# Key and query stacks filled by copies of four heads, from weights laid out by dimension

### What is the reference?

```python
q_c = _ln(x) @ W_qc + b_qc                      # 100 x 512 for each batch row
kv_c = _ln(context) @ W_kvc + b_kvc             # 722 x 1024
k_c, v_c = jnp.split(kv_c, 2, axis=-1)
q_c, k_c, v_c = (a.reshape(B, -1, 16, 32).transpose(0, 2, 1, 3) for a in (q_c, k_c, v_c))
w = softmax(einsum('bhqd,bhsd->bhqs', q_c, k_c) * scale)
c_attn_out = einsum('bhqs,bhsd->bhqd', w, v_c)
```

### What was edited?

The columns of the query and key weights and their biases are permuted on the host inside each group of 128 features: instead of (head, dimension) the order is (dimension, head). The 128 partitions of a part then read as 32 dimensions by 4 heads, and one copy of 128 rows fills 32 rows of `k_stack` for four heads. `q_stack` gets the head within the group ahead of the group, so that a copy can take one or three groups of features together; the first group is copied once it alone is ready. The semaphores and indices follow. ScalarE waits for all query copies ahead of the first TS step.

```diff
--- before.py
+++ after.py
@@ -35,7 +35,7 @@
 HALF = 362
 KEYS = (slice(0, 362), slice(362, S))
 STACK = 3 * HD
-K_DMAS = 16 * 3 * HPF
+K_DMAS = 16 * 3
 ROWS = STACK + 2 * HPF
 NEVER = -30000.0
 
@@ -344,7 +344,7 @@
     mem.update(region("stack_place", NH * S, [(f"mod{m}_raw", w2k, F32) for m in range(4)], [("k_stack", [ROWS, NH, S], F32R)],
                       slot_layout(range(7, 12), "lo"), slot_layout(range(7, 12), "raw")))
     mem.update(region("qkv_place", CT * D + NH * T, [(f"w{n}_raw", w2k, F32) for n in ("q", "sk", "sv")],
-                      [("v1", [P, CT, D], F32), ("q_stack", [ROWS, NH, T], F32R)],
+                      [("v1", [P, CT, D], F32), ("q_stack", [ROWS, HPF, FC, T], F32R)],
                       slot_layout(range(12, 15), "lo"), slot_layout(range(12, 15), "raw")))
     mem.update(region("proj_place", 4096, [("wproj_raw", w2k, F32), ("wqc_raw", w2k, F32)],
                       [("k_hi_late", [P, 2, S], F32R), ("k_lo_late", [P, 2, S], F32R), ("mlp0_hi", [P, 2, D], F32R)],
@@ -394,7 +394,7 @@
     landed = {n: sem(f"landed_{n}") for n in ["x", "xt"] + CHUNKS + list(range(MC))}
     ctx0_landed, ctx1_landed = [sem(f"ctx0_{t}") for t in range(CT)], sem("ctx1")
     k_landed = [[sem(f"k_landed{b}_{f}") for f in range(FC)] for b in range(B)]
-    q_landed = [sem(f"q_landed{r}") for r in range(HPF)]
+    q_landed = [sem(f"q_landed{g}") for g in range(2)]
     out_stored = sem("out_stored")
     names = ("silu_done w_hi w_lo w_lo_pool zeroed mod_mm mod_copied mod_turned mod_added gated_x pool_set mask_done rows_set cleared "
              "st_x mv_x rstd_x_done x_normed st_c mv_c rstd_c_done ctx_normed x_turned xm_ready0 xm_ready1 "
@@ -472,6 +472,7 @@
 
         def stack_k(bt, f):
 
+
             if bt == 0:
                 sp.wait_ge(sm["mod_mm"], 4)
             else:
@@ -479,10 +480,8 @@
             hi, lo = k_parts(bt, f)
             for i, part, done in ((0, hi, "k_hi_done"), (2, hi, "k_hi_done"), (1, lo, "k_lo_done")):
                 sp.wait_ge(sm[done], NTH[("K", bt, f, 1)])
-                for r in range(HPF):
-                    sp.dma_start(k_stack[i * HD:(i + 1) * HD, HPF * f + r, :].bitcast(F32),
-                                 part[r * HD:(r + 1) * HD, :].bitcast(F32)
-                                 ).then_inc(k_landed[bt][f], 16)
+                sp.dma_start(k_stack[i * HD:(i + 1) * HD, HPF * f:HPF * f + HPF, :].bitcast(F32), part.bitcast(F32)
+                             ).then_inc(k_landed[bt][f], 16)
 
         load("ctx0")
         for step in PLAN:
@@ -496,11 +495,11 @@
                     sp.dma_start(k_stack[STACK:ROWS, HPF * f:HPF * f + HPF, :].bitcast(F32),
                                  k_stack[STACK:ROWS, 0:HPF, :].bitcast(F32)).then_inc(rows_landed, 16)
             elif step[0] == "qstack":
-                sp.wait_ge(sm["q_split"], FC)
-                for r in range(HPF):
-                    for i, part in enumerate((q_hi, q_hi, q_lo)):
-                        sp.dma_start(q_stack[i * HD:(i + 1) * HD].rearrange("d (f r) t -> d r f t", r=HPF)[:, r].bitcast(F32),
-                                     part[r * HD:(r + 1) * HD].bitcast(F32)).then_inc(q_landed[r], 16)
+                for g, (first, last) in enumerate(((0, 1), (1, FC))):
+                    for i, part, done in ((0, q_hi, "q_high"), (1, q_hi, "q_high"), (2, q_lo, "q_split")):
+                        sp.wait_ge(sm[done], last)
+                        sp.dma_start(q_stack[i * HD:(i + 1) * HD, :, first:last, :].rearrange("d r f t -> d r (f t)").bitcast(F32),
+                                     part[:, first:last, :].rearrange("p f t -> p (f t)").bitcast(F32)).then_inc(q_landed[g], 16)
             elif step[0] == "final":
                 for f in range(FC):
                     sp.wait_ge(sm["y_ready"], f + 1)
@@ -707,8 +706,8 @@
             elif kind == "M":
                 h, = arg
                 bt, head = divmod(h, NH)
-                if h < HPF:
-                    pe.wait_ge(q_landed[h], 3 * 16)
+                if h in (0, HPF):
+                    pe.wait_ge(q_landed[h // HPF], 3 * 16)
                 if h == 0:
                     pe.wait_ge(sm["q_split"], FC)
                 if h >= 2:
@@ -716,7 +715,7 @@
                 if head % HPF == 0:
                     pe.wait_ge(k_landed[bt][head // HPF], K_DMAS)
                 for half in range(2):
-                    mm = pe.matmul(bank[0:N, M_BANKS[h % 2] + half, 0:HALF], q_stack[0:STACK, head, cols(bt)],
+                    mm = pe.matmul(bank[0:N, M_BANKS[h % 2] + half, 0:HALF], q_stack[0:STACK, head % HPF, head // HPF, cols(bt)],
                                    k_stack[0:STACK, head, HALF_AT[half]:HALF_AT[half] + HALF], start=True, stop=True)
                 mm.then_inc(sm["m_mm"], 1)
             elif kind == "NT":
@@ -742,7 +741,7 @@
                     if t == 3 and (h + 2) % HPF == 0 and (h + 2) // HPF < UNITS:
                         pe.wait_ge(sm["nt_copied"], (h + 2) // HPF + 1)
                     mm = pe.matmul(bank[0:n, TS_BANK + t // 3, (t % 3) * N:(t % 3 + 1) * N],
-                                   k_stack[:, head, at_t:at_t + n], q_stack[:, head, cols(bt)], start=True, stop=True)
+                                   k_stack[:, head, at_t:at_t + n], q_stack[:, head % HPF, head // HPF, cols(bt)], start=True, stop=True)
                     if t % 3 == 2:
                         mm.then_inc(sm["ts_mm"], 1)
             elif kind == "PV":
@@ -947,10 +946,13 @@
                 u, = arg
                 bt, f = divmod(u, FC)
                 act.wait_ge(sm["nt_mm"], u + 1)
-                act.activation(q_stack[STACK:ROWS, HPF * f:HPF * f + HPF, cols(bt)],
+                act.activation(q_stack[STACK:ROWS, :, f, cols(bt)],
                                nt_rows.unsqueeze(1).to_broadcast([2 * HPF, HPF, N]), ACT.Copy).then_inc(sm["nt_copied"], 1)
             elif kind == "TS":
                 h, = arg
+                if h == 0:
+                    for landed_part in q_landed:
+                        act.wait_ge(landed_part, 3 * 16)
                 if h >= 2 * HPF:
                     act.wait_ge(sm["cpv_mm"], h // HPF - 1)
                     act.wait_ge(sm["sum_done"], h - 2 * HPF + 1)
@@ -1329,8 +1331,14 @@
         c = chunked(a)
         return [c[:, :, i:i + D] for i in range(0, c.shape[2], D)]
 
+    def by_dimension(a):
+
+        a = _np.asarray(a)
+        return a.reshape(a.shape[:-1] + (-1, HPF, HD)).swapaxes(-1, -2).reshape(a.shape)
+
     x, cond, context = _np.asarray(x), _np.asarray(cond_1024), _np.asarray(ctx_1024)
-    biases = [L0_xcond_b_mod, L0_xcond_b_qkv, L0_xcond_b_proj, L0_xcond_b_qc, L0_xcond_b_kvc,
+    w_kvc, b_kvc = _np.asarray(L0_xcond_W_kvc), _np.asarray(L0_xcond_b_kvc)
+    biases = [L0_xcond_b_mod, L0_xcond_b_qkv, L0_xcond_b_proj, by_dimension(L0_xcond_b_qc), by_dimension(b_kvc[:D]), b_kvc[D:],
               L0_xcond_b_cproj, L0_xcond_b_mlp1, L0_xcond_b_mlp2]
 
     w1 = chunked(L0_xcond_W_mlp1).reshape(P, FC, MC, P).transpose(2, 0, 1, 3).reshape(MC, P, 1, D)
@@ -1339,8 +1347,8 @@
         "bias_cols": _np.ascontiguousarray(_np.concatenate([_np.asarray(v) for v in biases]).reshape(-1, P).T),
         "ident": _np.eye(P, dtype=_np.float32),
         "w_chunks": _np.ascontiguousarray(_np.stack(
-            columns(L0_xcond_W_mod) + columns(L0_xcond_W_qkv) + columns(L0_xcond_W_proj) + columns(L0_xcond_W_qc)
-            + columns(L0_xcond_W_kvc) + columns(L0_xcond_W_cproj))),
+            columns(L0_xcond_W_mod) + columns(L0_xcond_W_qkv) + columns(L0_xcond_W_proj) + columns(by_dimension(L0_xcond_W_qc))
+            + columns(by_dimension(w_kvc[:, :D])) + columns(w_kvc[:, D:]) + columns(L0_xcond_W_cproj))),
         "w_mlp": _np.ascontiguousarray(_np.concatenate([w1, w2], axis=2)),
     }
     in_maps = []
```

### What did one profiled run look like?

The page is one execution under the profiler, slowest core; times in us unless marked ns, Lnnn a source line. Parts: engine busy times, 40 slices in busy tenths (PEclk is TensorE's granted clock), DMA queues, the critical chain, the costliest instruction groups (busy, mean ns, idle before and its releaser), DMA issues.

```text
span 271.9 us, 5501 instructions; the slowest of 8 cores (264.7 to 271.9 us)
## 1 busy us (share of the span) xinstructions
PE 238.7 (88%) x2144; PEld 213.2 (78%) x2144; DVE 154.4 (57%) x365; ACT 109.2 (40%) x238; POOL 62.0 (23%) x63
## 2 busy tenths in 40 slices
PE   0068999999999999999799899779999979899992
PEld 0057778468999998899589898658998968899992
DVE  1787120157566548532668866614467566978745
ACT  2052232063444332232136544354245238387730
POOL 0003000058000000000024433226144305574700
PEclk9997999999999999999889999965699999999999
DMA  5999999400065655205403554694980198000001
GB/s 155 294 344 339 326 317 351 149 0 2 14 149 122 94 131 138 57 0 126 132 2 83 117 131 116 132 312 86 284 331 4 43 313 347 0 0 2 0 0 60
DMA packets 13630, 38.09 MB, mean 140 GB/s; under 512 B 2822, under 2 KB 4998, under 8 KB 11790
## 3 DMA queue, kind: packets, MB, share of 16 engines
q1 hardware_dynamic: 13174, 37.64, 47.6%
q10 hardware_dynamic: 432, 0.11, 0.2%
HBM read 26.95 MB, written 0.41 MB: 101 GB/s over the span
## 4 chain that ended last, share of the span: by engine, by line
PE 70%; DVE 8%; SPq 8%; DMA 7%; ACT 3%; issue 2%; DVEq 0%
PE bank L277 10%; PE bank L744 6%; SPq L483 5%; PE bank L844 4%; PE bank L284 4%; PE bank L563 4%; PE bank L577 4%; PE bank L565 3%; PE bank L564 3%; PE bank L719 3%; DMA c_raw<-in_ctx_dram 3%; PE bank L578 3%; PE bank L579 3%; PE bank L761 3%; SPq L502 2%; DMA mlp_raw<-in_w_mlp_dram 2%
## 5 line engine op out<-in xcount | busy, mean ns | idle before, releaser
L1303 POOL TENSOR_TENSOR sums<-probs 128x300 f32<-128x300 f32 x32 | 26.9, 840 | 118.4 <-ACT probs L959 118.4
L1182 DVE TENSOR_REDUCE neg_top<-bank 100x1 f32<-100x724 f32 x32 | 28.9, 909 | 22.6 <-PE bank L719 22.4
L959 ACT ACTIVATE probs<-bank 128x300 f32<-128x300 f32 x64 | 23.8, 418 | 27.4 <-PE bank L744 25.5
L744 PEld LDWEIGHTS bank<-q_stack,k_stack 104*128 104x128 f32 x192 | 26.7, 202 | 0.7 <-issue 0.4
L744 PE MATMUL bank<-q_stack,k_stack 104*128 104x100 f32 x192 | 26.2, 277 | 0.0
L1284 POOL TENSOR_TENSOR mlp_lo<-mlp_raw,mlp_hi 128x512 fp32r<-128x512 f32 x16 | 21.6, 1373 | 10.4 <-ACT mlp_hi L866 10.4
L577 PE MATMUL bank<-c_hi,wk_hi 128*128 128x362 f32 (+1 forms) x64 | 23.4, 366 | 0.4 <-DVE k_lo L1099 0.4
L578 PE MATMUL bank<-c_lo,wk_hi 128*128 128x362 f32 (+1 forms) x64 | 21.4, 334 | 0.0
L579 PE MATMUL bank<-c_hi,wk_lo 128*128 128x362 f32 (+1 forms) x64 | 21.3, 333 | 0.0
L539 PE MATMUL bank<-identity,c_raw 128*128 128x128 f32 (+1 forms) x48 | 7.3, 310 | 15.0 <-DVE c_raw L1036 15.0
L866 ACT ACTIVATE mlp_hi<-mlp_raw 128x512 fp32r<-128x512 f32 x32 | 18.3, 618 | 5.3 <-DMA mlp_raw<-in_w_mlp_dram 5.3
(11 more groups left out here) (162 smaller groups left out, 514.5 us busy)
## 6 DMA issues: line engine op xcount, KB each, us to landing
mlp_raw<-in_w_mlp_dram SPq DMA_DIRECT2D x16, 512.0 KB, 9.4
mod_raw<-in_w_chunks_dram SPq DMA_DIRECT2D x6, 1024.0 KB, 15.1
k_stack<-k_hi SPq DMA_DIRECT2D x48, 90.2 KB, 2.2
c_raw<-in_ctx_dram SPq DMA_DIRECT2D x10, 256.0 KB, 5.7
k_stack<-k_lo SPq DMA_DIRECT2D x24, 90.2 KB, 2.2
k_stack<-k_hi_late SPq DMA_DIRECT2D x16, 90.2 KB, 5.0
wv_raw<-in_w_chunks_dram SPq DMA_DIRECT2D x1, 1024.0 KB, 10.1
wq_raw<-in_w_chunks_dram SPq DMA_DIRECT2D x1, 1024.0 KB, 18.8
```

The costliest lines, as they stand in the source:

```text
L744: mm = pe.matmul(bank[0:n, TS_BANK + t // 3, (t % 3) * N:(t % 3 + 1) * N], k_stack[:, head, at_t:at_t + n], q_stack[:, head, cols(bt)], st ...
L1182: dve.tensor_reduce(neg_top[:, h:h + 1], bank[0:N, M_BANKS[h % 2]:M_BANKS[h % 2] + 2, 0:HALF], AX.XY, ALU.max, negate=True).then_inc(sm["n ...
L1303: pool.tensor_tensor(sums[:, h % SUM_BUFFERS], p[:, 0:3, :], p[:, 3:6, :], ALU.add).then_inc(sm["sum_done"], 1)
```

### What were the times without the change?

| | us |
|---|---|
| median of 3 runs (range) | 273.62 (272.73 to 273.79) |
| the profiled execution's own time | 273.67 |
| its span on the slowest core (8 cores: 264.7 to 271.9) | 271.9 |
| TensorE matmul busy, slowest core | 238.7 (88%) |
| VectorE / ScalarE / GpSimd busy | 154.4 / 109.2 / 62.0 |
| copies into `k_stack` from key parts | 96 of 90.2 KB |
| copies into `q_stack` | 12 of 100.0 KB |

### What happened to the run time?

Run time went up by 1.9%.

| | before | after |
|---|---|---|
| median, us (range) | 273.18 (272.35 to 273.79) | 277.84 (276.19 to 279.57) |
| ratio, 95% interval | | 1.0189 (1.0135 to 1.0243) |
| span of the profiled execution, slowest core | 271.9 | 277.8 |
| spans of the 8 cores | 264.7 to 271.9 | 268.7 to 277.8 |

The change made the kernel 1.9% slower, 4.7 us; the interval lies wholly above 1. In some executions of any of these kernels the cores of one die are granted a lower clock and take some per cent longer, so kernels are compared by executions without that, and where a profile shows such cores, a core of the other die is read.

A forecast was written before the change was run, and what follows sets the result against it. TensorE sets the pace except when waiting for stack copies or, through ScalarE, a weight load. 3.1 us of ScalarE wait, 1.1 and 0.9 of copy waits and 8.6 of low clock make 13.7; 13.5 taken from 273.6: 260.0 us, range 256 to 267.

The forecast's parts named there:

- Fewer issues free the queue.: Issuing queue: nine of twelve issues leave each key group, which holds it about 2 us instead of 8.9.
- Its bytes stay, so I expect it landed 3 us earlier: Key group's copies: fewer issues but the same bytes, so the group lands 3 us earlier rather than 7.
- The load leaves earlier, so ScalarE's 4.0 us vanish.: First MLP load, behind the key group: leaves some 6 us earlier, covering ScalarE's 4.0 us standstill; 3.1 us gained.
- The waits for copies, 1.1 and 0.9 us, go.: TensorE's waits for key copies (1.1 us) and query copies (0.9 us) vanish, all on the path.
- The early key groups ... give nothing: Early key groups of the first batch row: hidden behind projections, so no gain from them.
- The low clock, 8.6 us, mostly comes back.: Behind TensorE's hole, granted clock 0.59 over 21 us: about 8.6 us lost, most of it regained.
- The way to the other side: Copies of 128 rows into 32 partitions land several us later; TensorE waits more, low clock stays: 278 us; slower 0.05.

### Why was the prediction wrong?

The forecast was 260.0 us (256 to 267), faster with a chance of 0.91; the kernel took 277.84 us against 273.18. The main cause is the slow landing of the merged key copies: a row of 2,888 bytes took 389 to 394 ns instead of 206 to 209, and the full DMA engines moved 118 GB/s. With the key copies alone cut back to twelve a group, one a head, the kernel took 270.04 us. What makes such copies slow is which partitions they write, shown by two kernels with six copies a group that differ only in the 16 partitions that a copy writes: 278.42 us and 119 GB/s with neighbouring partitions, 260.49 us and 227 GB/s with every second one. That it is the same in the changed kernel's own copies of 128 rows is inferred, as said below.

- **Fewer issues free the queue.** Right. A group's issues took 2.3 us instead of 8.9, and the load behind them left 5.7 us earlier (about 6 forecast).
- **"Its bytes stay, so I expect it landed 3 us earlier".** The step that failed. It counted bytes and issues and took the speed of the old pattern for the new one. The group begun at 143.89 us landed after 11.4 us; before, the same group took 10.5. The trace of before had the speed of the old pattern (125 GB/s at a DMA share of 0.58), but nothing in it says that it would hold.
- **The load leaves earlier, so ScalarE's 4.0 us vanish.** Failed with it: the load queued behind the slow copies and its data was used at 176.9 us instead of 177.2. ScalarE stood still for 2.6 us there instead of 4.0, but for 2.7 instead of 1.3 us at the next load, 5.3 us in both kernels. TensorE's waits for probabilities stayed at 3.6 us (3.7 before).
- **The waits for copies, 1.1 and 0.9 us, go.** Half right. The query wait is gone on every core. How much time it is worth is not isolated: the kernel with the new query stack and twelve key copies a group took 270.04 us against 271.55, ratio 0.9927, but its key rows were faster too (115 ns). The key waits grew from 1.3 to 5.3 us on the slowest cores, from 2.5 to 5.0 on average.
- **"The early key groups ... give nothing".** Wrong in sign: they cost. The part buffers are held until their copies have landed, ScalarE waited 6.3 us for them instead of 2.0, and the score steps began 2.0 us later.
- **The low clock, 8.6 us, mostly comes back.** It did not, as the waits that stand ahead of it stayed. Between 120 and 225 us the slowest core ran TensorE at 1.2 GHz, half of its full clock, for 20.5 us before and for 20.5 us after, in other places (12.8 and 12.3 us on average over the cores). With fast copies the step held: with copies to every second partition seven of the eight cores kept the full clock from 178 to 199 us (0.59 to 0.84 before), and the kernel took 260.49 us. That is nearly the time forecast for the change itself, which supports the way from early landing to full clock, but it took other copies than those forecast.
- **The way to the other side** was named: a copy of 128 rows into 32 partitions that lands later than twelve small ones, 278 us. It was the case that came, and it had been given 0.05.

How far the place of the writes explains the changed kernel itself is inferred. Its copies write all 32 partitions, four rows into each, and the trace does not say which engine carries which row. With the writes kept and the reads taken from 32 partitions instead of 128 the engines reached 197 GB/s and the kernel took 264.39 us, so the form of the writes alone is not it. Reads over all partitions alone are not it either: in the kernel with one head in a copy they ran at 115 ns a row. What is left is how 128 source rows are dealt out over 32 destinations. The Trainium skill, "DMA: Bandwidth & Descriptors", section "The descriptor swizzle", says that in a 128-partition transfer an engine gets four neighbouring partitions and four more that lie 32 further on. If the copy here is dealt out that way by its source, four neighbouring rows go to one destination partition, and the engines work first on partitions 0 to 7 and 16 to 23 and then on the rest: on 16 of the 32 at a time, in four sets of four, as many as in the slow kernel with 16 neighbouring partitions. No run here shows the engines' numbers.

The Trainium skill, "SBUF — State Buffer", section "Door 1: The DMA port swizzle", ties a transfer's rate to how many of 16 ports its partitions reach: 104 GB/s for partitions 0 to 15, 189 for 0 to 31. The runs show the same step but come out higher: 119 GB/s for 16 neighbouring partitions, 197 and 227 where a copy's writes are spread over 32. By the formula in that section of the Trainium skill every second partition of 32 reaches as many ports as all 32, and the 227 GB/s of the copies to every second partition agree with that.

What stays open: how a copy of 64 rows, read from every second partition and written to 32, is dealt out (rows at 311 to 322 ns, 271.43 us), and a gap of 2.2 us among TensorE's matmuls on the changed kernel's slowest core, for which the profile names no releaser. Such gaps are up to 0.8 us before and up to 2.2 us in the kernel with one head in a copy. In the changed kernel one of the three stretches of low clock stands behind it.

### What carries over to other kernels?

Merging small SBUF copies pays only if the merged copy lands as fast. Work out the rate from bytes over DMA share, and ask into which partitions neighbouring rows go: sixteen neighbouring partitions took the DMA engines to 119 GB/s here, every second of 32 to 227. With four rows to a partition the merged copy cost 1.9% and copies to 16 neighbouring partitions 2.5%, while copies to every second partition gained 4.4%. And a copy that nobody waits for still holds its source buffer: count its landing time against the next writer of that buffer.

### What did the runs show of the hardware?

- Reads can limit as well. Twelve copies that read 32 neighbouring partitions took 206 to 209 ns a row; the same twelve writes at the same pace of issue, read from every fourth partition, took 115 to 116 ns.
- A row's time in a short burst does not show a limit on writes: 115 to 125 ns (medians of 32 rows, by core) for the first 64 rows of the changed kernel's first group, 352 to 453 ns after them.
- The issue of a copy costs SyncE's queue about 0.6 us whether it has 16, 32, 64 or 128 rows (medians of 0.58 to 0.61 us on the slowest cores). Single issues took up to 2.4 us, and copies that read 32 partitions four times over took up to 1.4 us in the median; no run shows why.
